# ScalarE empties three side banks one place ahead and copies support with skip; GpSimd adds the skip's bias

### What does this kernel compute?

```python
# layer 0, four heads of 32
row_zero = all(adj == 0, axis=-1, keepdims=True)
adj = where(row_zero, 1e-6, adj)
support = x @ weight                                  # split into H=4 heads of D=32
f1, f2 = support . weight_u, support . weight_v        # per head
w = leaky(f1[:, None] + f2[None, :], 0.2)              # b h i k
masked = w @ adj                                       # b h i j, four 512x512x512 products a graph
attn = softmax(where(masked != 0, masked, -inf), -1)   # 0 where masked == 0
out = attn @ support
x1 = layernorm(x + tanh(out + bias + x @ proj_w.T + proj_b))
# layer 1, dense
v, q, k = relu(x1 @ Wv.T + bv), relu(x1 @ Wq.T + bq), relu(x1 @ Wk.T + bk)
h = clip((q @ k.T) * adj0, 0, 9e13) - 9e15 * (1 - adj0)  # adj0 is adj as it came in
y = layernorm(x1 + softmax(h, -1) @ v)
```

### What was edited?

The places at which ScalarE empties x1's flips, q and k move forward by one in its own order, in turns that have head tiles; TensorE's order stays. The copies of support take the whole bank, support and skip together, and free it; their wait for the sum that last read the skip is now ScalarE's. VectorE's 32 additions of the bias leave its order. GpSimd adds the bias to a graph's whole skip in place, once a graph, behind the split of head 3 and ahead of the next graph's adj_r; the sum on VectorE waits for it.

```diff
+AHEAD_JOBS = ("x1t", "q", "k")
...
+        self.emptied_at = {s - (name in AHEAD_JOBS and self.heads): name for s, name in self.job.items()}
...
-                    to = support[t.p] if name[:5] == "first" else support[1 - t.p]
-                    nc.scalar.copy(to[:, at:at + 2, :], into[:].rearrange("p (b n) -> p b n", b=2)[:, :, 0:P])\
-                        .then_inc(s_support, 1)
-                    return
+                    to = xw[t.p] if name[:5] == "first" else xw[1 - t.p]
+                    if t.prev:
+                        act.wait_ge(s_pre, t.g)
+                    op = nc.scalar.copy(to[:, at:at + 2, :], into[:].rearrange("p (b n) -> p b n", b=2))
                 op.then_inc(s_read[t.place[name]], 1)
...
-                    if s in t.job and t.job[s] in SCALAR_JOBS:
-                        side_out(t, t.job[s])
+                    if t.emptied_at.get(s) in SCALAR_JOBS:
+                        side_out(t, t.emptied_at[s])
...
 def add_skip(t):
                 dve.wait_ge(s_att, t.g)
-                for name in ("first_sp0", "first_sp1") if t.g == 1 else ("sp0", "sp1"):
-                    dve.wait_ge(*read(t.before if t.g == 1 else t.before.before, name))
+                dve.wait_ge(s_skip, t.g)
...
-            def bias_skip(t, name):
-                at = 2 * int(name[-1])
-                into = skip[t.p] if name[:5] == "first" else skip[1 - t.p]
-                dve.wait_ge(s_support, t.support[name] + 1)
-                if t.prev:
-                    dve.wait_ge(s_pre, t.g)
-                dve.wait_ge(s_bias, 1)
-                nc.vector.tensor_tensor(into[:, at:at + 2, :], ..., ALU.add).then_inc(s_read[t.place[name]], 1)
...
-                    if t.job.get(s, "")[-3:-1] == "sp":
-                        bias_skip(t, t.job[s])
...
+            def bias_skip(t, graph, names):
+                for name in names:
+                    pool.wait_ge(*read(t, name))
+                pool.wait_ge(s_bias, 1)
+                nc.gpsimd.tensor_tensor(skip[graph % 2], skip[graph % 2], bias_row[:].rearrange("p (o n) -> p o n", o=1)
+                                        .broadcast_to([P, NB, P]), ALU.add).then_inc(s_skip, 1)
...
                 if t.heads:
                     split(t, 3)
+                if g == 0:
+                    bias_skip(t, 0, ("first_sp0", "first_sp1"))
+                if t.next and t.heads:
+                    bias_skip(t, g + 1, ("sp0", "sp1"))
```

More of the change, by code:

```diff
@@ L127, in __init__ @@
             self.read_end[place] += 1
[L128 to L131, removed]
         self.base = before.base + NB * before.dense + H * NB * before.heads if before else 0
@@ L322, in build @@
         s_lo = sem("w_lo_ready")
-        s_support = sem("support_copied")
+        s_skip = sem("skip_biased")
         s_bias = sem("bias_row_ready")
```

### Where does the old version spend its time?

How to read it: one execution, slowest core, us unless ns; L and a number is a source line. 1 busy time by engine, 2 the same in 40 slices (tenths; PEclk the granted TensorE clock), 3 DMA queues, 4 the chain that set the end, 5 groups by cost and what they waited for, 6 DMA issues and landing times.

```text
span 877.6 us, 15385 instructions
## 1 busy us (share of the span) xinstructions
PE 842.1 (96%) x4632; PEld 636.2 (72%) x4632; DVE 665.9 (76%) x1710; ACT 663.0 (76%) x1440; POOL 552.1 (63%) x434
## 2 busy tenths in 40 slices
PE   4999999999999999999999999999999999999975
PEld 2876777686877768777786877868686786868743
DVE  4665969688696968869696896869789696987554
ACT  5877787869878786876869787786977878697744
POOL 3766658575775857576586757748566685757110
PEclk9999999999999999999999999999999999999988
DMA  4231541735435262532536255262623416240000
GB/s 149 50 80 39 98 109 46 167 63 138 81 77 120 52 164 66 130 80 60 145 53 160 65 111 100 62 148 53 159 64 84 124 40 163 51 111 13 13 0 25
DMA packets 74098, 77.10 MB, mean 88 GB/s; under 512 B 6304, under 2 KB 56608, under 8 KB 74016
## 3 DMA queue, kind: packets, MB, share of 16 engines
q1 hardware_dynamic: 73584, 75.52, 38.0%
q10 hardware_dynamic: 432, 0.59, 0.2%
HBM read 41.55 MB, written 5.18 MB: 53 GB/s over the span
## 4 chain that ended last, share of the span: by engine, by line
PE 86%; DVE 2%; issue 1%; ACT 0%; POOL 0%; ACTq 0%; POOLq 0%; DVEq 0%
PE score L467 48%; PE flip L492 9%; PE headsT L510 6%; PE side L566 6%; PE score L478 6%; PE flip L558 3%; PE side L561 2%; PE side L550 1%; PE flip L550 1%; PE headsT L518 1%; PE flip L556 1%; PE score L566 1%; PE side L545 1%; PE side L558 0%; DVE d_max L784 0%
## 5 line engine op out<-in xcount | busy, mean ns | idle before, releaser
L467 PE MATMUL score<-adj_r,w_hi 128*128 128x512 f32 x1024 | 309.1, 423 | 2.9 <-DVE w_lo L801 2.8
L988 POOL TENSOR_TENSOR w_lo<-w,w_hi 128x1024 fp32r<-128x1024 f32 x126 | 301.7, 2394 | 10.3
L467 PE MATMUL score<-adj_r,w_lo 128*128 128x512 f32 x1024 | 276.5, 392 | 0.0
L650 ACT ACTIVATE prob<-neg_h,neg_max 128x512 f32<-128x512 f32 x256 | 184.2, 720 | 105.2 <-DVE neg_max L759 103.6
L749 DVE TENSOR_SCALAR zero_pen<-score 128x512 bf16<-128x512 f32 x256 | 171.6, 670 | 120.3 <-PE score L467 119.7
L467 PEld LDWEIGHTS score<-adj_r,w_hi 128*128 128x128 f32 x1024 | 181.3, 189 | 62.2 <-issue 29.7
L981 POOL CAST w_hi<-w 128x1024 fp32r<-128x1024 f32 x126 | 131.1, 1041 | 150.6 <-PE score L467 93.5
L467 PEld LDWEIGHTS score<-adj_r,w_lo 128*128 128x128 f32 x1024 | 192.3, 188 | 43.4
L759 DVE CUSTOM_DVE_ANT_0 neg_h<-score,zero_pen 128x512 f32<-128x512 f32 x256 | 177.0, 691 | 34.2 <-DVE zero_pen L749 0.7
L684 ACT ACTIVATE w<-f_all,f,row_scale 128x512 f32<-128x512 f32 x252 | 198.8, 809 | 0.0
L666 ACT COPY probT<-flip 128x512 f32<-128x512 f32 x192 | 110.1, 574 | 44.4 <-PE flip L492 44.2
(11 more groups left out here) (107 smaller groups left out, 839.2 us busy)
## 6 DMA issues: line engine op xcount, KB each, us to landing
pairT<-turned SPq DMA_DIRECT2D x224, 128.0 KB, 2.3
adj_sb<-in_adj SPq DMA_DIRECT2D x15, 1024.0 KB, 7.0
f_all<-f_rows_dram SPq DMA_DIRECT2D x60, 256.0 KB, 8.2
xT_sb<-in_xT SPq DMA_DIRECT2D x16, 256.0 KB, 8.5
x_sb<-in_x SPq DMA_DIRECT2D x16, 256.0 KB, 2.9
out<-out_sb SPq DMA_DIRECT2D x16, 256.0 KB, 2.6
f_rows_dram<-f_rows SPq DMA_DIRECT2D x15, 64.0 KB, 6.3
adj_sb<-in_adj ACTq DMA_DIRECT2D x2, 256.0 KB, 7.1
```

Source lines behind the costliest of these rows:

```text
L467: mm = nc.tensor.matmul(score[s % RING][:], part[:, b, i * P:(i + 1) * P], adj_r[t.p][:, b, :], start=(part is w_hi[k] and b == 0), stop=( ...
L650: op = nc.scalar.activation(prob[s % RING][:], neg_h[s % RING][:], ACT.Exp, scale=-1.0, bias=neg_max[t.p][:, i, h:h + 1], accum_out=sums[t ...
L988: nc.gpsimd.tensor_tensor(w_lo[h % 2][:, part, :], w[h % 2][:, part, :], w_hi[h % 2][:, part, :].bitcast(F32), ALU.subtract).then_inc(s_lo, 1)
```

### How fast was the old version?

| | before |
|---|---|
| time, median of three | 880.56 us |
| profiled execution | 879.43 us, span 877.6 us, granted clock 0.992 |
| TensorE matmul busy | 842.1 us (96%) |
| VectorE busy | 665.9 us (76%) |
| ScalarE busy | 663.0 us (76%) |
| GpSimd busy | 552.1 us (63%) |
| bias on the skip (VectorE, line 865) | 32 of 0.42 us |
| support copy (ScalarE, line 616, 256 columns) | 32 of 0.36 us |
| copy of 512 columns (ScalarE, line 666) | 192 of 0.57 us |
| low part of w (GpSimd, line 988, 1024 elements a row) | 126 of 2.39 us |
| GpSimd's waits for ScalarE's logits (line 981) | 54.1 us in 44 |

### Faster or slower?

Change in run time: -0.55%.

The changed kernel takes 876.38 us (median of six, 874.94 to 877.86) against 880.86 us for the kernel before (median of six, 879.94 to 884.62): a ratio of 0.9945, 95% interval 0.9929 to 0.996. The profiled execution took 876.66 us, its span is 874.9 us.

What follows compares the result with a forecast made beforehand. TensorE was taken as the bound, busy 842.1 of 877.6 us. Removing two waits gave 880.56 - 3.8 = 876.8, up to 1 us less for the flip or 3.8 more for VectorE; 877.2 was taken, range 874.8 to 881.0.

Steps and rivals of the forecast that it cites:

- The sum, 880.56 - 3.8 = 876.8, taken as 877.2: Whole kernel: two TensorE waits before q vanish, 2 x 1.9 = 3.8 us off 880.56; 877.2 us predicted.
- The early copy of x1's flips (its transposes) falls into ScalarE's idle 3.72 us, so both waits go: Before q in two turns: copying one place earlier uses ScalarE's idle time and removes both TensorE waits, 3.8 us.
- VectorE sheds 32 additions, which may take the 1.0 us before a flip: On VectorE: 32 additions of 0.42 us leave, possibly removing TensorE's 1.0 us wait before x1's flip in the second turn.
- A long instruction of VectorE that may move to another place: row_zero on VectorE, about 2.25 us instead of 0.17 in two turns, might move and cost up to 3.8 us more.
- What is added lies off the path: ScalarE's copies grow about 0.2 us; GpSimd's addition of about 1.2 us a turn hides in 54.1 us of waits.
- ScalarE held up by the early places, 890 us: ScalarE awaits x1, q or k while ready exponentials are held back: 14 turns lose some 0.7 us each, about 890 us.

### Why the time was foreseen and the reason was not

The main cause: taking the bias of the skip off VectorE brings that engine 0.9 us sooner to its small operation row_zero in 13 of its 16 turns, and so out of the way of a 2.4 us subtraction on GpSimd behind which it had stood in two turns. That part of the change alone, with every copy at its old place, took 876.53 us, ratio 0.9936 to the kernel before; the whole change took 876.38 us, ratio 0.9945. The early copies alone gave 0.9973 and left the meetings in place. The forecast gave its best chance, 0.62, to a change within 0.5%; the median is 0.55% faster, and its interval takes in 0.5%.

- *The sum, 880.56 - 3.8 = 876.8, taken as 877.2*: measured 876.38. The size is nearly right: TensorE's two waits of 1.9 us before q, the product that makes the queries, are gone, and the profiled execution of after gains 2.1 and 2.3 us in the two turns and is 4.3 us ahead by the last heads product (831.95 against 836.28; each graph's heads are closed by one such product). That it came out right is luck: the sum counted two waits that the other part of the change takes away as well.
- *The early copy of x1's flips (its transposes) falls into ScalarE's idle 3.72 us, so both waits go*: this is the step that failed. The copy does fall early (it ends 2.9 us before q), but the 3.72 us of idle time had already gone: VectorE no longer comes late there. With the early copies alone VectorE still came late in three turns; q was then on time, and TensorE waited for exponentials at the dense stage instead, so that those turns took 52.5 to 53.8 us where an undisturbed one takes 51.4. When VectorE was made late in 13 turns by 0.5 us of idle reductions, the kernel before took 919.05 us and the one with the early copies 895.75: that is 3.2 and 1.4 us a turn over 877, so the early copy saves 1.8 us per meeting on average there, but it doesn't make up for one, and in the changed kernel there is none to make up for.
- *VectorE sheds 32 additions, which may take the 1.0 us before a flip*: the additions went, the wait stayed (1.1 us). What they brought was a place in time, not length. Before, row_zero came 0.87 us ahead of TensorE's flip of x1 in an ordinary turn, which left it 0.10 us ahead of GpSimd's subtraction; after, 1.79 us, inside the 1.04 us cast that stands before the subtraction. There it waits 0.8 us in most turns and nothing follows from it. Moving it back by 0.5 us in the changed kernel cost nothing (877.23 us); the same 0.5 us in the kernel before cost 38.
- *A long instruction of VectorE that may move to another place*: the prediction took 2.25 us as the instruction's length, with no cause. It began 0.17 us behind a GpSimd subtraction and ended 0.02 us behind its end. With the two row operations in a form that also writes an accumulator, and nothing else changed, none took over 0.16 us and the kernel before came to 878.12 us, ratio 0.994. The Trainium skill, "SBUF — State Buffer", section "Who interferes with whom", says that the plain scalar operation on VectorE can use the port pair that VectorE shares with GpSimd, that the one who comes first holds it for its whole instruction, and that the accumulating form doesn't take it; all three agree with these rows. That it is this port pair no run shows by itself; what the runs show is that who comes first and the form of the operation decide.
- *What is added lies off the path*: right. The copies of support and skip together take 0.58 us (0.36 before, for support alone), GpSimd's addition 1.30 us against 1.2 estimated, and TensorE waits for neither.
- *ScalarE held up by the early places, 890 us*: it did not happen. In the turn looked at ScalarE waits 1.49 us for the flips of x1, copies them, and then still waits 0.35 us for the maximum of its next exponential: nothing that was ready was held back.

By the last heads product the profiled execution is 4.3 us ahead, at the end 2.7: from 842 to 858 us TensorE was granted 0.68 of its full clock (so partly 1.2 and partly 2.4 GHz), and in the corresponding 846 to 862 before 0.79, both behind an idle 4.9 us. The program's tail is the same in both; why the clock came back later this time stays open, and the medians differ by 4.5 us.

### What carries over to other kernels?

An operation on a few numbers that shows 2 us in the profile may be standing, as it was here: look at what GpSimd runs from its start to its end before believing in its length. VectorE's plain scalar operation took 0.17 us where it began 0.10 us ahead of GpSimd's 2.4 us subtraction, and 2.25 us where it began 0.17 us behind it. Where two such operations come that close, move the small one, or give it a form that doesn't stand (here the accumulating one), rather than shorten anything. And when a change has two parts that would each explain a gain, run each alone: here the part that looked like the cause gave 0.3% and the one that looked like housekeeping 0.6%.

### What was not expected of the hardware?

The same 1.9 us gap of TensorE has two prices. With 13 of them in one execution (the kernel before with VectorE made 0.5 us late), turns that kept the clock took 53.5 us, 2.1 us over the undisturbed 51.4, and turns in which the granted clock fell behind the gap (0.64 over the four microseconds from 205 on) took 55.1, 3.7 us over it. The kernel before, with few gaps, spread from 880.6 to 886.8 us over 15 runs; that this comes from how many meetings an execution has, and whether the clock falls behind them, fits these prices but was not shown.
